# Row scales, rows and router logits of the linear layer made inside its rounds, scales of the last attention on GpSimd, and a reordered opening of two attentions

**Profiler page.** How to read it: one execution, slowest core, us unless ns; L and a number is a source line. 1 busy time by engine, 2 the same in 40 slices (tenths; PEclk the granted TensorE clock), 3 DMA queues, 4 the chain that set the end, 5 groups by cost and what they waited for, 6 DMA issues and landing times. The chain is left out here.

```text
span 1619.2 us, 39934 instructions
## 1 busy us (share of the span) xinstructions
PE 1232.0 (76%) x14170; PEld 1000.4 (62%) x14170; DVE 1007.6 (62%) x2413; ACT 785.2 (48%) x2251; POOL 665.2 (41%) x1017
## 2 busy tenths in 40 slices
PE   4899997865999077650657899996089399999878
PEld 3778886545998066550645777775089266666546
DVE  5678884533665657641446777795056489999733
ACT  1545552323665056520433444442066289999842
POOL 3233430673455036506565644641635534443100
PEclk9999997887999579855887999997599589999989
DMA  7950000112221320001332000000131100000001
GB/s 183 229 100 13 14 4 1 45 50 57 70 69 57 109 93 21 1 1 46 98 110 110 17 23 12 11 4 7 47 123 56 59 23 17 17 12 9 2 14 39
DMA packets 100915, 79.83 MB, mean 49 GB/s; under 512 B 11632, under 2 KB 94576, under 8 KB 99824
## 3 DMA queue, kind: packets, MB, share of 16 engines
q1 hardware_dynamic: 91760, 58.86, 14.2%
q0 software_dynamic: 8960, 18.43, 3.4%
HBM read 46.71 MB, written 30.55 MB: 48 GB/s over the span
## 5 line engine op out<-in xcount | busy, mean ns | idle before, releaser
L408 ACT ACTIVATE big<-bankS 128x1024 f32<-128x1024 f32 x128 | 131.1, 1024 | 218.0 <-PE bankS L482 218.0
L1598 POOL DMA_INDIRECT outputs<-big,places x152 | 146.3, 963 | 160.6 <-DVE big L1631 148.1
L1648 ACT ACTIVATE key_on<-bankS,b 128x128 f32<-128x128 f32 x528 | 152.9, 367 | 85.6 <-PE bankS L1666 85.4
L1611 DVE COPY big<-w_big 128x512 f32 (+1 forms) x152 | 60.7, 400 | 198.1 <-PEq L1528 84.8
L210 DVE TENSOR_REDUCE xnT<-bankS 128x8 f32<-128x1024 f32 x128 | 156.4, 1222 | 32.8 <-PE bankS L475 32.6
L475 PE MATMUL bankS<-kz,two 32*128 32x256 f32 x1024 | 155.1, 422 | 12.7 <-ACT two L437 5.1
L482 PE MATMUL bankS<-two 32*128 32x256 f32 x1024 | 150.3, 409 | 6.2 <-issue 5.1
L786 ACT ACTIVATE big<-big,top 128x128 f32<-128x128 f32 x512 | 152.9, 389 | 4.3 <-DVE top L656 4.3
L1666 PE MATMUL bankS<-key_on,big 128*128 128x128 f32 x1056 | 150.5, 284 | 4.6 <-issue 1.8
L1520 POOL DMA_INDIRECT rows_in<-key_neg,slots x128 | 123.5, 965 | 70.2 <-issue 37.8
L1660 PE MATMUL bankT<-ident,big 128*128 128x128 f32 x152 | 43.1, 288 | 136.8 <-DMA big<-rows_in 136.0
(11 more groups left out here) (333 smaller groups left out, 3209.3 us busy)
## 6 DMA issues: line engine op xcount, KB each, us to landing
big<-rows_in SPq DMA_DIRECT2D x38, 258.0 KB, 2.8
rows_in<-key_neg SPq DMA_DIRECT2D x5, 1548.0 KB, 13.6
ctxT<-in_ctxT SPq DMA_DIRECT2D x96, 64.0 KB, 1.8
w_big<-in_w SPq DMA_DIRECT2D x2, 2304.0 KB, 18.7
big<-outputs SPq DMA_DIRECT2D x8, 512.0 KB, 4.1
back<-outputs SPq DMA_DIRECT2D x16, 256.0 KB, 3.6
w_big<-in_w SPq DMA_DIRECT2D x2, 2048.0 KB, 11.3
outputs<-big,places POOLq DMA_INDIRECT x152
```

Source lines behind the costliest of these rows:

```text
L408: nc.scalar.activation(B.probsT[n % 2][:, pair * 1024:(pair + 1) * 1024], ST[:], ACT.Exp).then_inc(expd, 1)
L1598: nc.gpsimd.indirect_dma_start(core.outputs, bass.IndirectOffsetOnAxis(ap=core.places[:, t:t + 1], axis=0), X.y[:, t % 8 * D:(t % 8 + 1) * ...
L1648: last = nc.scalar.activation(X.hT[t.in8 % 4][:, k * P:(k + 1) * P], S[t.slot][:, k * P:(k + 1) * P], w.act, bias=w.b1[:, bass.ds(e * C + ...
```

**Timings so far.**

| what | us |
| --- | --- |
| median of 3 runs | 1625.47 |
| the profiled execution's own time | 1620.97 |
| its span | 1619.2 |
| PE, DVE, ACT, GpSimd busy over the span | 1232.0, 1007.6, 785.2, 665.2 |
| busy in 600.00 to 698.00 (rounds of the linear attention): PE, DVE, ACT, GpSimd | 67.02, 66.44, 53.88, 53.60 |
| busy in 698.00 to 723.40 (scales, rows and logits of layer 1): PE, DVE, ACT, GpSimd | 20.10, 11.29, 5.00, 0.00 |
| busy in 842.00 to 861.00 (opening of layer 2's attention): PE, DVE, ACT, GpSimd | 3.49, 8.79, 1.86, 12.34 |
| busy in 1264.00 to 1283.00 (opening of layer 3's attention): PE, DVE, ACT, GpSimd | 4.23, 8.98, 0.81, 11.80 |
| busy in 1283.00 to 1538.00 (rounds of layer 3's attention): PE, DVE, ACT, GpSimd | 239.57, 234.78, 232.61, 98.65 |
| mean granted TensorE clock in 698.00 to 723.40 (share of full speed) | 0.50 |

**Computes.**

```python
def _layernorm(x, axis=-1, eps=1e-05):
    m = jnp.mean(x, axis=axis, keepdims=True)
    v = jnp.var(x, axis=axis, keepdims=True)
    return (x - m) / jnp.sqrt(v + eps)
...
    x = x + jnp.tanh(g_xattn[1]) * _L1_xattn_ref(_layernorm(x, axis=-1), ctx_1024, ctx_1024, mask_BxS2_ff1, ...)
    x = x + jnp.tanh(g_ffn[1]) * _L1_ffn_ref(_layernorm(x, axis=-1), L1_ffn_Wr, L1_ffn_br, ...)
...
    # _L1_ffn_ref
        logits = tokens @ Wr + br
        probs = jax.nn.softmax(logits, axis=-1)
        expert = jnp.argmax(probs, axis=-1)
        max_prob = jnp.take_along_axis(probs, expert[:, None], axis=-1)
```

**Modification.** Layer 1's attention takes over what its scale block and norm_and_route did: GpSimd makes mean and inverse deviation of each group of four tiles at the end of a round (new_scales), VectorE norms those rows a round later (new_row), TensorE transposes them and multiplies by the router after the last rounds (turn_rows, logits). Layer 3's attention gets new_scales too, and its scale block goes; its norm_and_route stays. In layers 2 and 3 the opening is reordered: GpSimd clears its buffers first, keys and values of tile 0 are made before x is ready, VectorE makes the first moments, and the later feed_x calls and fetches move. New scales of layers 0 and 2 are made one step later (at step n + 9 in place of n + 8) and their rows one step later. The five large writes of empty rows go to DRAM in another layout.

```diff
@@ -137,7 +137,7 @@
     there = lambda n: 0 <= n < NB
     LOGITS = [S[:, 0:BLOCK * E], S[:, 512:512 + BLOCK * E]]
     rowsT = (lambda q: tile_of(core.xnT, q, BLOCK * P)) if nr.dense else (lambda q: core.probsT[q % 2][:])
-    ROWS_FROM = 21
+    ROWS_FROM = 22
...
@@ -160,8 +160,8 @@
             for n in range(NB):
                 if fed and n in (1, 2):
                     fetch(n + 1)
-                if fed and n % 4 == 0 and 8 <= n:
-                    fetch(n // 4 + 2) if n // 4 + 2 < NB // 4 else None
+                if fed and n % 4 == 2 and 6 <= n < 4 * NBLK - 12:
+                    fetch(n // 4 + 3)
                 load(n)
                 for to, source in empties[(n - 3) // 2:(n - 1) // 2] if 3 <= n and n % 2 else []:
...
                 nc.vector.tensor_scalar(core.key_on[:, part], raw[:, part], core.pad[:, 0:1], core.pad[:, 1:2], ALU.mult, ALU.add).then_inc(key_ready, 1)
 
+            def first_scales():
+                dve.wait_ge(stats_old, BLOCK)
+                four = slice(0, BLOCK)
+                moments(nc, dve, first_part, 0, core.stats[:, 0:BLOCK * 6], core.mean[:, four], core.var[:, four], core.half_sum[:, four], core.half_gap[:, four])
+                nc.vector.tensor_scalar(core.var[:, four], core.var[:, four], EPS, None, ALU.add).then_inc(norm_ready, 1)
+
             for b in STEPS:
                 if fed and b == STEPS[0]:
+                    prepare()
+                    out_bias()
                     place_of_padding()
                     keys_on(0)
                 if fed and there(b + 7):
                     old_stats(b + 7)
+                if fed and b + 7 == BLOCK - 1:
+                    first_scales()
                 if fed and b in (0, 8, 16):
...
@@ -383,21 +393,30 @@
                     last = nc.gpsimd.memset(B.top[s][:], 0.0)
                 last.then_inc(zeroed, 1)
 
+            def first_power():
+                pool.wait_ge(norm_ready, 1)
+                nc.gpsimd.tensor_tensor(core.rstd[:, 0:BLOCK], core.var[:, 0:BLOCK], core.minus_half[:], ALU.pow).then_inc(norm_ready, 1)
+
+            clear()
             for b in STEPS:
-                if b == -3:
-                    clear()
-                if there(b + 1):
+                if fed and b == -7:
+                    spread_k(0)
+                if there(b + 1) and (b + 1 > 0 or not fed):
                     spread_k(b + 1)
                 if b == 0:
                     pool.wait_ge(bo_ready, 1)
                 if there(b):
                     bias_x(b)
-                if there(b - 5) and (b - 5) % 4 == 3 and b - 5 < NB - 1:
-                    new_scales((b - 5) // 4)
-                if fed and there(b + 8) and (b + 8) % 4 == 0:
-                    feed_x((b + 8) // 4)
                 if fed and there(b + 7) and (b + 7) % 4 == 3:
-                    norm_scales((b + 7) // 4)
+                    norm_scales((b + 7) // 4) if b + 7 > 3 else first_power()
+                if there(b - 9) and (b - 9) % 4 == 0 and b - 9 < NB - BLOCK:
+                    new_scales((b - 9) // 4)
+                if fed and b == -8:
+                    feed_x(0)
+                if fed and b == -4:
+                    feed_x(1)
+                if fed and 8 <= b + 10 < NB and (b + 10) % 4 == 0:
+                    feed_x((b + 10) // 4)
             last_power()
 
...
                 if there(b - 2):
                     exponentials(b - 2, 1)
-                if there(b + 1):
+                if fed and b == STEPS[0]:
+                    keep_k_v(0)
+                if there(b + 1) and (b + 1 > 0 or not fed):
                     keep_k_v(b + 1)
                 if there(b + 2):
...
@@ -550,21 +572,29 @@
                 wait(pe, o_out, n + 1)
                 nc.tensor.matmul(O[:, 256:384], core.oT[:], w.wo[:], start=True, stop=True).then_inc(y_ready, 1)
 
+            def mix_bias():
+                pe.wait_ge(bvb_ready, 1)
+                nc.tensor.matmul(O[:, 256:384], B.bvb[:], w.wo[:], start=True, stop=True).then_inc(bo_mixed, 1)
+
             for b in STEPS:
+                if fed and b == STEPS[0]:
+                    mix_bias()
+                    keys_values(0)
                 scores(b, 0, b - 2)
-                if there(b + 1):
+                if there(b + 1) and (b + 1 > 0 or not fed):
                     keys_values(b + 1)
+                if fed and b == -1:
+                    queries(0)
...
                 sp.dma_start(core.ctxT[n % 4][:], core.ctxT_dram[n:n + 1].rearrange("o d t -> d (o t)")).then_inc(ctx_in[n % 4], 16)
                 for to, source in later[max(n - 3, 0) * 2:max(n - 2, 0) * 2]:
@@ -634,7 +665,11 @@
                 nc.vector.tensor_scalar(B.bog[:], B.bog[:], core.gate[:, w.gate:w.gate + 1], None, ALU.mult).then_inc(bo_ready, 1)
 
             def keys_values(n):
-                wait(dve, projected, n + 1)
+                if n == 0:
+                    dve.wait_ge(kv_first, 1)
+                    dve.wait_ge(key_part, 1)
+                else:
+                    wait(dve, projected, n + 1)
...
             for b in STEPS:
                 if b == STEPS[0]:
+                    out_bias()
                     keys_on(0)
+                    keys_values(0)
                 if there(b + 8):
                     old_stats(b + 8)
+                if b + 8 == BLOCK - 1:
+                    first_scales()
                 if b in (0, 8, 16):
                     keys_on(b // 8 + 1)
-                if there(b + 1):
+                if there(b + 1) and b + 1 > 0:
                     keys_values(b + 1)
                 if there(b):
...
@@ -728,6 +777,30 @@
                 wait(pool, xn_ready, n + 1)
                 xt = tile_of(core.x, n)
                 nc.gpsimd.tensor_tensor(xt, xt, B.bog[:], ALU.add).then_inc(x_biased, 1)
+
+            def new_scales(g):
+                wait(pool, stats_new, 4 * g + 4)
+                st = core.stats[:, g * 24:(g + 1) * 24].rearrange("p (n c) -> p n c", c=6)
+                mean, var, gap, rstd = (t[:, 4 * g:4 * g + 4] for t in (core.mean, core.var, core.half_gap, core.rstd))
+                nc.gpsimd.tensor_tensor(gap, st[:, :, 1], st[:, :, 4], ALU.subtract).then_inc(new_part, 1)
+                nc.gpsimd.tensor_tensor(mean, st[:, :, 1], st[:, :, 4], ALU.add).then_inc(new_part, 1)
+                nc.gpsimd.tensor_tensor(var, st[:, :, 2], st[:, :, 5], ALU.add).then_inc(new_part, 1)
+                wait(pool, new_part, 8 * g + 2)
+                nc.gpsimd.tensor_tensor(gap, gap, gap, ALU.mult).then_inc(new_part, 1)
+                nc.gpsimd.tensor_scalar(mean, mean, 0.5, None, ALU.mult).then_inc(new_part, 1)
+                wait(pool, new_part, 8 * g + 5)
+                nc.gpsimd.tensor_scalar(gap, gap, 0.25 * D, None, ALU.mult).then_inc(new_part, 1)
+                wait(pool, new_part, 8 * g + 6)
+                nc.gpsimd.tensor_tensor(var, var, gap, ALU.add).then_inc(new_part, 1)
+                wait(pool, new_part, 8 * g + 7)
+                nc.gpsimd.tensor_scalar(var, var, 1.0 / D, EPS, ALU.mult, ALU.add).then_inc(new_part, 1)
+                wait(pool, new_part, 8 * g + 8)
+                nc.gpsimd.tensor_tensor(rstd, var, core.minus_half[:], ALU.pow).then_inc(new_ready, 1)
+
+            def last_power():
...
@@ -762,20 +835,34 @@
                     last = nc.gpsimd.memset(B.vz[s][:], 0.0)
                 last.then_inc(zeroed, 1)
 
+            def first_power():
+                pool.wait_ge(norm_ready, 1)
+                nc.gpsimd.tensor_tensor(core.rstd[:, 0:BLOCK], core.var[:, 0:BLOCK], core.minus_half[:], ALU.pow).then_inc(norm_ready, 1)
+
+            clear()
             for b in STEPS:
-                if b == -4:
-                    clear()
-                if there(b + 1):
+                if b == -8:
+                    spread_k(0)
+                    mask_bias(0)
+                if there(b + 1) and b + 1 > 0:
                     spread_k(b + 1)
                     mask_bias(b + 1)
                 if b == 0:
                     pool.wait_ge(bo_ready, 1)
                 if there(b):
                     bias_x(b)
-                if there(b + 9) and (b + 9) % 4 == 0:
-                    feed_x((b + 9) // 4)
                 if there(b + 8) and (b + 8) % 4 == 3:
-                    norm_scales((b + 8) // 4)
+                    norm_scales((b + 8) // 4) if b + 8 > 3 else first_power()
+                if there(b - 6) and (b - 6) % 4 == 0 and b - 6 < NB - BLOCK:
+                    new_scales((b - 6) // 4)
+                if b == -9:
+                    feed_x(0)
+                if b == -5:
+                    feed_x(1)
+                if 8 <= b + 11 < NB and (b + 11) % 4 == 0:
+                    feed_x((b + 11) // 4)
+            last_power()
+            pool.wait_ge(new_ready, NBLK)
...
@@ -864,8 +951,9 @@
                 wait(pe, q_out, n)
                 wait(pe, v_out, n)
                 wait(pe, probsT_out, 4 * (n - 3) + 3)
```

(121 more changed lines are left out.)

61 lines of the change are left out of this document (46 added, 15 removed).

**Outcome.** The kernel takes 1579.68 us, median of 4 runs (1575.76 to 1580.26), against 1624.15 us for the kernel before, median of 4 (1617.41 to 1626.24). The profiled execution took 1579.93 us, its span is 1578.2 us.

What follows compares the result with a forecast made beforehand. The prediction took chains of short steps, not a full engine, to bound the kernel where the change acts. Gains of 8 + 6 + 5 + 1.5 = 20.5 us, less 1.5 us for later tails, gave 19 us: 1606.5 us, range 1597 to 1617.

Steps and rivals of the forecast that it cites:

- Layers 0 and 2, their rounds: Attentions of layers 0 and 2: only a loss of 1.5 us, for the later tails of these layers.
- Layer 1: From last statistics to routing: 25.6 us falls to about 16, 9 gained; 1 us off for the rounds, net 8 us.
- The term of the rounds: Layer 1's rounds: 2.9 us of GpSimd scales mostly hidden in 3.2 us of waiting a round; 1 us lost.
- Layer 2's opening: Start of layer 2's attention: tile about 4.5 us sooner, first scores about 3 us after it, not 5.8; 6 us gained.
- Layer 3's opening: Start of layer 3's attention: the same chain as in layer 2's opening is shortened, 5 us gained.
- The seam behind layer 3: From the last attention's end of statistics to the first norm: 4.7 us falls to 3 us, 1.5 us gained.
- The rival: Unhidden new scales stretch seven rounds each of layer 1 by 4 us, layer 3 by 3 us: 1654 us; slower 0.03.

**Why the prediction was wrong.**

The direction was right and the size was not: 19 us were forecast, 44.5 measured. The main cause of the gain is one that the forecast had not priced at all. In layer 2's attention, GpSimd had three jobs in the same step out of four (new scales 2.9 us, feeding 2.3, scales for the norm 3.0) on top of the 2.5 us it does in every step: 10.7 us against the 6.32 us that the other engines need. The keys of the next tile came that late, and the step behind it was long as well (7.9 us). The forecast's sum has no term for this. The change moves the three jobs to three different steps; none then exceeds 6.32 us, and the 32 tiles' outputs span 191.0 us in place of 217.5, 26.5 us less. With only these jobs put back in one step, the changed kernel went from 1579.7 to 1606.3 us (from 0.9728 to 0.9878 of the kernel before) and layer 2's attention from 257.4 to 277.4 us; with only the new scales taken out of the crowded step of the kernel before, the interval fell from 10.7 to 7.75 us.

Step by step:

- Layers 0 and 2, their rounds: forecast a loss of 1.5 us for later tails, and nothing else. This is the step that failed: with only these jobs and the new layout put into the kernel before, the ratio was already 0.9742. The forecast read the moved calls only for when their results come, not for what share of a step they fill. GpSimd's average, 50% busy in layer 2's rounds (112.2 of 226 us), hid that one step in four was full. The later tails are real: from the last output to routing it is 2.8 us longer in layer 2 and 1.9 us in layer 0.
- The layout of the empty rows: not priced. Five writes of 1548 KB took a median of 13.6 us to land and take 6.6 now, for the same bytes. Four steps of layer 0 took 9.8, 6.7, 10.9 and 7.1 us in place of 6.3, and now take 6.3; layer 0 as a whole gained 8.6 us. With the old layout alone put back, layer 0 ended at 276.8 us in place of 266.6, the span grew by 9.0 us and the ratio to the kernel before rose from 0.9728 to 0.9818. The layout is shown to be the cause; the way from the crowded DMA engines to TensorE is not. The loads of ctxT, each tile's context, were not late (in the step of 9.8 us the load had landed 11 us before its use); TensorE stood idle for 2.83 us ahead of a product that waits for nothing the profile shows. "DMA: Bandwidth & Descriptors" of the Trainium skill, section "Why small descriptors are slow (HBM only)", gives each packet a fixed overhead of about 3 cycles beside its 32-byte beats. An estimate from that for rows of 516 bytes, 16 beats, is 3 cycles more on 16, some 19%; the measured landing time halved, so the direction agrees, and for the size the measurement decides.
- Layer 1: forecast 8 us net, 9 gained behind the rounds less 1 in them. Behind the last statistics 8.4 us were gained (25.6 to 17.2), near the forecast, though only two of the eight groups of logits ran ahead of that point, and the forecast had four overlapped. The term of the rounds was mis-sized: they are 6.3 us longer, not 1. The forecast took GpSimd's 3.2 us of waiting a round as room, the mean of eight waits of which the first is 7.33 us. In the full rounds the wait is 2.15 us, less than the 2.9 us of the scales, and those rounds grew from 13.0 us to between 13.9 and 14.2. And in the last three, where each waits on a chain through GpSimd, scales of another group stand ahead of GpSimd's products with the learned gain, which x needs: in the last one ScalarE was done at 688.8 us and GpSimd came to it at 689.86. TensorE's last large group of products there took 3.62 us against 2.52, in a stretch granted 0.50 of the clock. Routing starts 3.6 us sooner than before, counted from layer 0's routing, of which about 2 us are 8.4 less 6.3 and the rest is spread over stages that the change does not touch.
- Layer 2's opening: forecast 6 us, with tile 0 at TensorE 4.5 us sooner. This step failed too. The memsets no longer hold up the norm, and the scales of the first group no longer wait for the second feeding. But the memsets did not fit into the wait for the first fetch (3.7 us of them, 2.8 us of fetch), and the scale of tile 0 was ready 10.6 us after the block's start against 10.2. Then the norm of tile 0 waited for the second feeding, by VectorE's order: the scale was ready at 840.74 us and the norm started at 843.34. The tile reached TensorE 14.1 us after the block's start, against 13.8. From the tile to the first scores it is 3.2 us in place of 5.8, as forecast, so they came 2.3 us sooner; over the first output the new opening is worth 1.7 to 2.8 us in two pairs of kernels.
- Layer 3's opening: forecast 5 us; the first output came 41.3 us after the block's start against 46.8, 5.5 us gained. A kernel with the old opening had 44.5, so 3.2 us is the lower reading.
- The seam behind layer 3: forecast 1.5 us, measured 2.1 (4.7 to 2.6).
- The rival, new scales that stretch the rounds of layers 1 and 3: in layer 3 the outputs span 226.9 us before and after, so its scales are wholly hidden. In layer 1 they are not, at 6.3 us.

What stays open is what the openings, layer 1 and layer 3 are worth together. The two causes above, put alone into the kernel before, gave a ratio of 0.9742 (0.9713 to 0.9772), as good as the whole change within the intervals. The profiled executions differ by 12.7 us instead (spans of 1590.9 and 1578.2), and stage by stage the kernels with the rest of the change are 2 to 4 us faster in layer 1's stretch and 6 to 9 in layer 3's. The single span with the two parts alone lies at the slow end of that kernel's runs (1582.9 to 1592.6), which may hold part of the difference.

**What to carry to other kernels.**

Read an in-order helper engine step by step, not by its average: sum what it does in its fullest step, and if that exceeds the period of the pipeline, every such step costs the excess and some more. Work that comes once in n steps goes into n different steps, one job each, before anybody looks for a faster instruction. When a change touches the layout of a transfer, compare packets, landing times and the busy share of the DMA engines even where the bytes are the same: here the old layout cost layer 0 about 9 us. Then check in the trace which engine stood idle and whether the load that one suspects was late at all; here it was not. And when a chain is shortened on one engine, check the order of the next engine's program, and whether what moves into a wait fits into it. Take the room for new work from the rounds where it will stand, not from a mean over all of them.

**What the runs showed of the hardware.**

- At the same 181 to 182 GB/s the DMA engines were 0.91 busy with the rows in small pieces and 0.50 with them contiguous on a partition, with 18,560 packets fewer out of 100,915. SyncE's issue of one small weight took 6.27 us, another 21.11 us, in the crowded stretch, where 0.43 us is usual.
- VectorE's norm of one tile took 3.43 us while GpSimd cleared buffers beside it in layer 2's old opening (seven memsets over 3.41 us), against 0.34 us usually. "SBUF — State Buffer" of the Trainium skill, section "SBUF: two separate sides", says that the port pair that GpSimd shares with VectorE's operations in a 2-port mode is an exclusive lock, and that the loser is blocked for the whole instruction. The trace agrees in that the norm was blocked, but here it lasted over all seven memsets, not one; whether the norm ran in such a mode no run here shows. In the new opening VectorE's scaling of the key bias took 0.62 us beside the first memset, of 0.63 us.
- The reordered opening did not raise TensorE's granted clock sooner. In layer 2 after the change it was 0.50, the level of 1.2 GHz, up to 869.2 us, 39 us after the block's start, and 1.00 behind it; pairs of score products took 0.64 us at 865 us and 0.38 us from 869.3 on. Before, it rose 31 us after the block's start. In the 38 us from 831 to 869 after the change TensorE was busy for 24.5 us, with a wait of 8.26 us up to 844.2; in the 31 us behind that stretch, granted 1.00, for 29.7.
- Some slow steps come with a lower granted clock. In layer 2 before, with one long step in four, it was 1.00 from 872.8 us with four falls to 0.50, each 3.4 to 6.9 us long, the first from 927.4 to 930.8; after the change it was 1.00 from 869.2 to 1067.2 us without a break. In layer 0 before, TensorE was idle for 2.30 us up to 97.2 us, and the granted clock was 0.50 from 98.0 to 101.4 us, but it stayed at 1.00 behind the stall of 2.83 us that ended at 78.8.
- At the end of layer 1's attention the groups of transposes and logits ran at 2.45 us each before and after, in a stretch granted 0.50 of full speed.
